# A vision-transformer layer: new prologue, and the second attention's 192 channels split as 128 + 64

## The edit

It does four things. (1) The first tile of x and the patch bias are loaded on ScalarE's queue, beside the patch weights on SP's, both in two halves with a semaphore each, and every large weight of the front has its own semaphore. (2) Twelve dummy products on a tile of zeros run before the first product, and the other dummy products read zeros too, are more in number at the start, and stand in other places. (3) The second attention's channels stand as 128 + 64 instead of 96 + 96: the q, k and v products take five fp16 products instead of six; keys and queries of the last 64 channels stand twice, on partitions 0 to 63 and 64 to 127, one copy for each half of the mixed heads; the bias is a pair of fp16 rows in a product of its own; GpSimd makes no keys any more, VectorE makes ten of the twelve full ones, ScalarE the rest. (4) The lists of calls of all engines are ordered anew.

```diff
-WARM = (12, 4, 4, 6, 10)
+START_FILL = 12
...
-        mw_f, mp_f = sb("mw_f", [HALF, 2, 3 * DIM]), sb("mp_f", [HALF, 2, DIM])
+        mw_f, mp_f = sb("mw_f", [P, 2, MW]), sb("mp_f", [HALF, 2, DIM])
...
-        mix1_in, mix2_in = sb("mix1_in", [HALF + 1, 2, HEADS]), sb("mix2_in", [HALF + 1, HEADS])
-        wl_c, mix2_f = sb("wl_c", [HALF, 2, HEADS]), sb("mix2_f", [HALF + 1, HEADS, MC2])
+        mix1_in, mix2_in = sb("mix1_in", [P, HEADS + H6]), sb("mix2_in", [HALF + 1, HEADS])
+        wl_c, mix2_f = sb("wl_c", [P, HEADS + H6]), sb("mix2_f", [HALF + 1, HEADS, MC2])
+        bias_in, bias_hi, less_hi = sb("bias_in", [REST, H6]), sb("bias_hi", [REST, H6], F16), sb("less_hi", [REST, 1])
+        bias_rows, ones_rows = sb("bias_rows", [REST, H6, TOKENS], F16), sb("ones_rows", [REST, P], F16)
...
+        warm_in = sb("warm_in", [P, 2 * DIM], F16)
...
-        y_hi, y_lo = hi_lo("y", [HALF, 2, P])
-
-        mq_f, mk_f = sb("mq_f", [HALF + 1, 2, P]), sb("mk_f", [HALF, P])
-        mkw = sb("mkw", [HALF + 1, 2, HEADS, P])
+        y_hi, y_lo, y_rest = (sb(f"y_{n}", [P, P], F16) for n in ("hi", "lo", "rest"))
+
+        mq_f = sb("mq_f", [P, 2, P])
+        mkw, mkw_rest = sb("mkw", [P, HEADS, P]), sb("mkw_rest", [P, H6, P])
...
-        BACK_LOADS = 3 + H6 + 1 + HEADS + 1
-        front_loaded, back_loaded = sem("front_loaded"), sem("back_loaded")
-        GROUPS = [(sem("wp_loaded"), 1), (sem("wq_loaded"), 1), (sem("wkv_loaded"), 2), (front_loaded, 3), (back_loaded, BACK_LOADS)]
-        LOADED = [GROUPS[g] for g in (0, 1, 2, 2, 3, 3, 4, 4, 4, 3)]
+        BACK_LOADS = 3 + FULL + 2 * (HEADS - FULL) + 4 + HEADS + 1
+        back_loaded = sem("back_loaded")
+        first_loaded = [sem(f"first_loaded{j}") for j in range(2)]
+        single = [(sem(f"{n}_loaded"), 1) for n in ("wq", "wk", "wv", "wo", "w1", "w2")]
+        LOADED = [(first_loaded[1], 2)] + single[0:5] + [(back_loaded, BACK_LOADS)] * 3 + single[5:]
...
-            load_x(0, 0)
-            load_weight(0, wp_f[:, :, :], w_patch)
-            sp.dma_start(rows_b[:, 0:DIM], row_vectors[0:DIM].partition_broadcast(P)).then_inc(patch_bias_loaded, 16)
+            for j in range(2):
+                sp.dma_start(wp_f[:, HB * j:HB * (j + 1), :], w_patch[:, HB * j:HB * (j + 1), :]).then_inc(first_loaded[j], 16)
...
-            for j in range(H6):
-                sp.dma_start(mix1_in[D2 * j:D2 * (j + 1), :, :], w_l[j].partition_broadcast(D2)).then_inc(back_loaded, 16)
-            sp.dma_start(mix1_in[HALF:HALF + 1, 0, :], b_l.partition_broadcast(1)).then_inc(back_loaded, 16)
+            for j in range(FULL):
+                sp.dma_start(mix1_in[D2 * j:D2 * (j + 1), 0:HEADS], w_l[j].partition_broadcast(D2)).then_inc(back_loaded, 16)
+            for b in range(2):
+                for j in range(HEADS - FULL):
+                    first_row = b * REST + D2 * j
+                    sp.dma_start(mix1_in[first_row:first_row + D2, HEADS:], w_l[FULL + j, b * H6:(b + 1) * H6].partition_broadcast(D2)).then_inc(back_loaded, 16)
+                for n in range(2):
+                    row = b * BIAS_STEP + n
+                    sp.dma_start(bias_in[row:row + 1, :], b_l[b * H6:(b + 1) * H6].partition_broadcast(1)).then_inc(back_loaded, 16)
...
-            def key_blocks(t, done, prev):
-
-                pool.wait_ge(S["mk_ready"], done)
-                if isinstance(prev, int) and prev == 0:
-                    pool.wait_ge(mix_ready, 1)
-                freed(pool, S["mixed_done"], prev)
-                keys, weights = keys_by_head(mk_f[:, :], 1, slice(H6, HEADS))
-                nc.gpsimd.tensor_tensor(mkw[0:HALF, 1, H6:HEADS, :], keys, weights, ALU.mult).then_inc(S["mkw_pool_ready"], 1)
...
-                hi_part(S["tr3_done"], bank(b1_psum, 0, 2 * P)[0:HALF], S["mv_done"], S["y_hi_ready"], flat(y_hi[:, :, :]), done, prev)
+                act.wait_ge(S["tr3_done"], done)
+                freed(act, S["mv_done"], prev)
+                nc.scalar.activation(y_hi[:, :], b1_psum[:, 0, 0:P], ACT.Copy)
+                nc.scalar.activation(y_rest[0:REST, :], b1_psum[0:REST, 0, P:2 * P], ACT.Copy).then_inc(S["y_hi_ready"], 1)
...
-                hi_part(S["mv_done"], b1_psum[0:HALF, 1, 0:P], S["mkw_pool_ready"], S["mk_ready"], mk_f[:, :], done, prev)
+                act.wait_ge(S["mv_done"], done)
                 if isinstance(prev, int) and prev == 0:
                     act.wait_ge(mix_ready, 1)
                 freed(act, S["mixed_done"], prev)
                 for g in range(H6):
-                    last = nc.scalar.activation(mkw[0:HALF, 1, g, :], b1_psum[0:HALF, 1, 0:P], ACT.Identity, scale=wl_c[:, 1, g:g + 1])
+                    nc.scalar.activation(mkw_rest[:, g, :], b1_psum[:, 1, 0:P], ACT.Identity, scale=wl_c[:, HEADS + g:HEADS + g + 1])
+                act.wait_ge(S["mq_ready"], done)
+                for g in range(LEFT, HEADS):
+                    last = nc.scalar.activation(mkw[:, g, :], b1_psum[:, 0, 0:P], ACT.Identity, scale=wl_c[:, g:g + 1])
                 last.then_inc(S["mkw_act_ready"], 1)
...
+                nc.scalar.dma_start(x_f[:, 0, HB * j:HB * (j + 1), :], x[0, :, HB * P * j:HB * P * (j + 1)].rearrange("p (a m) -> p a m", m=P)).then_inc(first_loaded[j], 16)
+            nc.scalar.dma_start(rows_b[:, 0:DIM], row_vectors[0:DIM].partition_broadcast(P)).then_inc(patch_bias_loaded, 16)
...
+            act.wait_ge(vectors_loaded, 16 * 4)
+            weight_hi(4, w1_hi[:, :, :], w1_f[:, :, :])
...
+            nc.vector.memset(warm_in[:, :], 0.0).then_inc(warm_ready, 1)
             nc.vector.memset(ident[:, :], 0.0).then_inc(to_fill_zeroed, 1)
-            nc.vector.memset(mix1_in[:, :, :], 0.0).then_inc(to_fill_zeroed, 1)
...
+            def split_bias():
+
+                dve.wait_ge(less_hi_set, 1)
+                for b in range(2):
+                    nc.vector.memset(less_hi[b * BIAS_STEP:b * BIAS_STEP + 1, :], 0.0)
+                nc.vector.tensor_copy(bias_hi[:, :], bias_in[:, :]).then_inc(bias_hi_ready, 1)
+                dve.wait_ge(bias_hi_ready, 1)
+                shape = [REST, H6, TOKENS]
+                nc.vector.scalar_tensor_tensor(out=bias_rows[:, :, :], in0=bias_hi[:, :].unsqueeze(2).to_broadcast(shape), scalar=less_hi[:, 0:1],
+                                               in1=bias_in[:, :].unsqueeze(2).to_broadcast(shape), op0=ALU.mult, op1=ALU.add).then_inc(bias_row_ready, 1)
...
-                lo_part(S["y_hi_ready"], S["y_lo_ready"], flat(y_lo[:, :, :]), bank(b1_psum, 0, 2 * P)[0:HALF], flat(y_hi[:, :, :]), done)
+                dve.wait_ge(S["y_hi_ready"], done)
+                nc.vector.tensor_tensor(y_lo[:, :], b1_psum[:, 0, 0:P], y_hi[:, :], ALU.subtract)
+                nc.vector.tensor_tensor(y_rest[REST:P, :], b1_psum[0:REST, 0, P:2 * P], y_rest[0:REST, :], ALU.subtract).then_inc(S["y_lo_ready"], 1)
...
-                keys, weights = keys_by_head(b1_psum[0:HALF, 0, 0:P], 0, slice(0, HEADS))
-                nc.vector.tensor_tensor(mkw[0:HALF, 0, :, :], keys, weights, ALU.mult).then_inc(S["mkw_left_ready"], 1)
-                nc.vector.tensor_scalar(flat(mq_f[0:HALF, :, :]), b1_psum[0:HALF, 0, P:3 * P], WEIGHT_DOWN, None, ALU.mult).then_inc(S["mq_ready"], 1)
+                shape = [P, LEFT, P]
+                nc.vector.tensor_tensor(mkw[:, 0:LEFT, :], b1_psum[:, 0, 0:P].unsqueeze(1).to_broadcast(shape),
+                                        wl_c[:, 0:LEFT].unsqueeze(2).to_broadcast(shape), ALU.mult).then_inc(S["mkw_left_ready"], 1)
+                nc.vector.tensor_scalar(flat(mq_f[:, :, :]), b1_psum[:, 0, P:3 * P], WEIGHT_DOWN, None, ALU.mult).then_inc(S["mq_ready"], 1)
...
-                    nc.tensor.matmul(bank(psum, 0, 2 * DIM), wqkv_hi[:, 0, 0, 0:P], wqkv_hi[:, 0, 0, 0:2 * DIM], start=True, stop=True)
+                    nc.tensor.matmul(bank(psum, 0, 2 * DIM), warm_in[:, 0:P], warm_in[:, :], start=True, stop=True)
...
             def patch(t, done, prev):
-                if isinstance(prev, int) and prev == 0:
-                    pe.wait_ge(LOADED[0][0], 16)
-                pe.wait_ge(S["x_loaded"][t % 2], 16 * (t // 2 + 1))
+                if t > 0:
+                    pe.wait_ge(S["x_loaded"][t % 2], 16 * ((t + 1) // 2))
                 freed(pe, S["v_ready"][0], prev)
                 freed(pe, S["v_ready"][1], prev)
                 for a in range(BLOCKS):
+                    if t == 0 and a % HB == 0:
+                        pe.wait_ge(first_loaded[a // HB], 32)
                     last = fp32_product(bank(a1_psum, 0, DIM), x_f[:, t % 2, a, :], wp_f[:, a, :], a == 0, a == BLOCKS - 1)
...
             def mqkv(t, done, prev):
                 weights_ready("mw", prev)
                 pe.wait_ge(S["y_lo_ready"], done)
                 for place, n in enumerate((2, 0, 1)):
-                    last = by_channel(b1_psum[0:HALF, 0, place * P:(place + 1) * P], mw_hi, mw_lo, n * HALF, HALF, y_hi, y_lo)
```

(128 more changed lines are left out.)

387 lines of the change are left out of this document (182 added, 205 removed).

## The computation

```python
# x: 16 images, 64 tokens each, DIM = 192, HEADS = 12
t = patches(x) @ w_patch + b_patch
t = softmax(q @ k.T * 64 ** -0.5) @ v @ w_out + b_out + t    # q, k, v = layernorm(t) @ w_qkv, 12 heads of 64
h = gelu(layernorm(t) @ w_ff1 + b_ff1) @ w_ff2 + b_ff2 + t

# second attention, 12 heads of d = 16 (this part changes its layout)
qkv = (layernorm(h) @ W_qkv)                                  # W_qkv: 192 x 576
attn = einsum('bhnd,bhmd->bhnm', q * d ** -0.5, k)
attn = softmax(einsum('bhnm,hg->bgnm', attn, W_l) + b_l)      # heads mixed before the softmax
attn = einsum('bhnm,hg->bgnm', attn, W_w) + b_w               # and behind it
attn = attn + lamb * (3 * (attn - I) @ attn + attn)
h = h + (attn @ v) @ W_proj + b_proj
out = h + int8_linear(layernorm(h), weight_t) * scale + bias
```

## The kernel as it stood

| | before |
|---|---|
| median of 3 runs | 284.02 us (280.17 to 285.03) |
| the profiled execution | 279.65 us, span 277.9 us |
| PE / PEld busy | 255.1 us (92%) / 205.7 us (74%) |
| DVE / ACT / POOL busy | 183.0 (66%) / 135.6 (49%) / 87.6 (32%) us |
| mean granted TensorE clock | 0.994 |

### Its profile

How to read it: one execution, slowest core, us unless ns; L and a number is a source line. 1 busy time by engine, 2 the same in 40 slices (tenths; PEclk the granted TensorE clock), 3 DMA queues, 4 the chain that set the end, 5 groups by cost and what they waited for, 6 DMA issues and landing times.

```text
span 277.9 us, 8669 instructions
## 1 busy us (share of the span) xinstructions
PE 255.1 (92%) x3620; PEld 205.7 (74%) x3620; DVE 183.0 (66%) x415; ACT 135.6 (49%) x319; POOL 87.6 (32%) x146
## 2 busy tenths in 40 slices
PE   2798988999999999999999999999999998889886
PEld 2466786887897888968897789688967877665563
DVE  4438479657884875769568867786779747446314
ACT  1263448359363754656477346554647448231020
POOL 1100440416532361227235324342416233322401
PEclk9999999999999999999999999999999999998999
DMA  6994100100010002000200000000000000000000
GB/s 184 401 373 87 46 13 4 59 4 2 11 48 2 4 1 75 2 4 0 73 2 2 1 17 2 5 1 17 2 4 0 17 2 4 14 4 0 17 1 14
DMA packets 5195, 10.54 MB, mean 38 GB/s; under 512 B 1380, under 2 KB 2628, under 8 KB 5156
## 3 DMA queue, kind: packets, MB, share of 16 engines
q1 hardware_dynamic: 5156, 9.99, 10.9%
HBM read 9.20 MB, written 0.79 MB: 36 GB/s over the span
## 4 chain that ended last, share of the span: by engine, by line
PE 62%; issue 15%; DVE 10%; POOL 7%; ACT 3%; DMA 1%; SPq 0%; POOLq 0%; DVEq 0%; ACTq 0%
PE b_psum L931 13%; PE a_psum L931 10%; PE a_psum L968 10%; PE b_psum L1114 7%; PE a_psum L1009 3%; POOL p L316 2%; PE b_psum L1139 2%; PE b_psum L1123 2%; POOL p L351 2%; PE b_psum L1097 2%; PE a_psum L926 1%; DMA wp_f<-in_w_patch 1%; PE a_psum L928 1%; PE a_psum L927 1%; PE b_psum L958 1%
## 5 line engine op out<-in xcount | busy, mean ns | idle before, releaser
L300 POOL TENSOR_TENSOR ve<-mv,eps_c 128x1 f32<-128x1 f32 x32 | 6.1, 190 | 86.8 <-DVE mv L649 86.8
L316 POOL TENSOR_TENSOR p<-e,row_inv 128x768 f32<-128x768 f32 x8 | 11.8, 1474 | 46.0 <-DVE row_inv L720 46.0
L931 PE MATMUL a_psum<-wp_f,x_f 128*128 128x192 f32 x96 | 19.1, 353 | 5.4 <-DMA wp_f<-in_w_patch 5.2
L1114 PE MATMUL b_psum<-mkw,mq_f 97*64 97x384 f32 (+1 forms) x128 | 23.7, 513 | 0.3 <-issue 0.3
L931 PEld LDWEIGHTS a_psum<-wp_f,x_f 128*128 128x128 f32 x96 | 17.5, 208 | 5.7 <-issue 5.6
L968 PE MATMUL a_psum<-h1s_hi,wqkv_hi 128*128 128x128 f16 x96 | 21.1, 220 | 0.0
L968 PE MATMUL a_psum<-h1s_hi,wqkv_lo 128*128 128x128 f16 x96 | 21.0, 219 | 0.0
L968 PE MATMUL a_psum<-h1s_lo,wqkv_hi 128*128 128x128 f16 x96 | 21.0, 219 | 0.0
L968 PE MATMUL a_psum<-h1s_rest,wqkv_hi 128*128 128x128 f16 x96 | 21.0, 219 | 0.0
L968 PE MATMUL a_psum<-h1s_rest,wqkv_lo 128*128 128x128 f16 x96 | 21.0, 219 | 0.0
L344 POOL TENSOR_TENSOR mkw<-mk_f,wl_c 96x768 f32<-96x768 f32 x8 | 11.7, 1467 | 22.0 <-ACT mk_f L454 22.0
(11 more groups left out here) (168 smaller groups left out, 795.8 us busy)
## 6 DMA issues: line engine op xcount, KB each, us to landing
x_f<-in_x SPq DMA_DIRECT2D x8, 384.0 KB, 3.2
wqkv_f<-in_w_qkv SPq DMA_DIRECT2D x3, 768.0 KB, 8.2
w_f<-in_w_ff SPq DMA_DIRECT2D x1, 768.0 KB, 10.0
out_h<-res SPq DMA_DIRECT2D x8, 96.0 KB, 1.6
wp_f<-in_w_patch SPq DMA_DIRECT2D x1, 576.0 KB, 4.0
wo_f<-in_w_out SPq DMA_DIRECT2D x1, 576.0 KB, 8.8
w_f<-in_w_ff SPq DMA_DIRECT2D x1, 576.0 KB, 11.5
mw_f<-in_mw_qkv SPq DMA_DIRECT2D x1, 432.0 KB
```

The costliest lines, as they stand in the source:

```text
L300: nc.gpsimd.tensor_tensor(ve[:, :], mv[:, 1:2], eps_c[:, :], ALU.add).then_inc(ve_ready, 1)
L316: nc.gpsimd.tensor_tensor(p1[:, :, :].rearrange("p (a b) m -> p b a m", b=2), e1_banks, inv.to_broadcast([P, 2, PAIRS, TOKENS]), ALU.mult) ...
L931: return nc.tensor.matmul(dst, a, b, start=first, stop=last)
L1114: last = nc.tensor.matmul(mixed[toks, b, :, :], mq_f[0:rows, half, toks], mkw[0:rows, half, b * H6:(b + 1) * H6, toks], start=(half == 0), ...
```

## Expected

The first tile's chain was taken to bound the prologue, and TensorE, busy 39.59 of 40 us, the steady state. 284.0 - 4 (prologue) - 4.5 (products) = 275.5, half a microsecond off for the tail: 275 us, range 269 to 281.

## On the chip

The kernel now needs 3.5% less time.

| | before | after |
|---|---|---|
| median (runs) | 282.29 us (4: 280.17 to 285.03) | 271.59 us (4: 270.02 to 273.13) |
| ratio, 95% interval | | 0.9645 [0.9528, 0.9762] |
| profiled execution, its span | 279.65 us, 277.9 us | 272.22 us, 270.4 us |
| PE / PEld busy | 255.1 / 205.7 us | 250.4 / 199.5 us |
| DVE / ACT / POOL busy | 183.0 / 135.6 / 87.6 us | 180.8 / 139.0 / 76.5 us |

The kernel is 3.5% faster. A second sample of the same changed kernel gave 271.49 us beside 280.48 (ratio 0.9711 [0.9659, 0.9763]). Medians and ranges take in all executions, while the ratios leave out slow ones, over 1.5% above the fastest of the same kernel, so a ratio can differ a little from that of the medians.

What follows compares the result with a forecast made beforehand.

Steps and rivals of the forecast that it cites:

- The prologue saves 4 us: Start of the kernel, bound by the first tile's chain: of about 5 us gained, 4 were counted as kept.
- The faster patch product brings 2.1 us: Prologue: products on zeros ahead bring TensorE to its fast level, so the patch product's 4.18 us shrinks, which gives 2.1 us.
- Halved loads bring 0.5 more: Prologue: the patch product waits 5.24 us for its data; halving the loads gives perhaps 0.5 us more.
- The first transpose no longer stands behind dummies that wait for a weight, 2 to 3 us: Prologue: dummies needing no weight end before the first tile's transpose has its input, which gains 2 to 3 us more.
- About 1 us of this is lost again to the front's weights: Prologue: part of 5 us is lost as query, key and value weights must still land and be split; 4 counted.
- The layout takes 0.75 us of products from each tile: Steady state, second attention: narrower q, k, v save 0.35 us and mixed scores 0.4, for each of 8 tiles.
- q and k: Second attention's q and k products: 20 in place of 24, at 0.056 us each, save 0.22 us a tile.
- v: Second attention's narrower v part: saves at most as much as q and k's 0.22 us, say 0.35 together.
- The mixed scores: Second attention: from about 2.8 us, half (1.4) stays, plus bias 0.3 and last 64 channels 0.4 to 0.7: 0.4 less.
- Of TensorE's saved time 4.5 us reach the end: Whole kernel: TensorE loses 6 us over 8 tiles, not regained in full where it waits at the ends, so 4.5.
- The strongest way to the other side: Each tile TensorE waits 1.5 us for ScalarE's late keys and the prologue stays weight-bound: 287 us; slower given 0.04.
- The tail gains 0.5 us by its shorter key chain: End of the kernel: the tail's key chain loses a GpSimd step, which takes half a microsecond off.

## Afterwards

### Why the prediction was right, and which of its steps missed

The forecast was 275 us (269 to 281), faster by over 2%. The kernel takes 271.6 us against 282.3, 3.5% less, and a second sample of it 2.9% less. Two causes of about equal size carry this. The first is the new prologue: put alone into the old kernel it took the time from 280.4 to 275.3 us (1.6% by the ratio, interval 0.2 to 2.9%), and its 4.5 us of lead stayed whole from the first tile's values to the last tile. In the whole change 2.1 of these are lost again right behind the first tile's values. The second is the new layout of the second attention together with the order of calls that suits it: from the end of the first tile's first part to that of the last tile's, the kernel takes 183.1 us instead of 186.2, 3.1 less, where the layout saves 3.8 us of TensorE's products. At an equal granted clock (1.000) the prologue alone took 273.2 and 273.7 us, and the whole change, with the one call behind those 2.1 us moved back, 269.4 to 269.9: 3.8 us for layout and order. The parts don't add up by themselves: the layout alone in the old order gained nothing (280.6 against 280.4 us).

The profiled executions are 7.5 us apart, near the forecast's sum of 9, and part of that is luck. The prologue was forecast at 4 and keeps 2.3, the products at 4.5 and bring 3.1 up to the last tile and 0.5 behind it; 1.3 us come from a granted clock that was lower at the end of the execution before, which the forecast did not have.

- **The prologue saves 4 us: right up to the first tile's values.** Their copy came 4.4 us earlier.
- **The faster patch product brings 2.1 us: this step failed. Halved loads bring 0.5 more: right, with the second queue that came with them.** The product did go from 4.18 to 2.25 us behind products on zeros. But what follows it waits for the patch bias, which landed at 9.0 us: the embedding started at 9.0 instead of 9.5. Without the twelve dummies at the start the product took 4.18 us again and started at 4.79 instead of 5.24 with the halved loads, and the embedding started at 9.1. So the loads brought 0.45 us and the faster product 0.1. The dummies did bring the first transpose and the first values 1.2 us forward by the products behind the patch, but the kernel took 271.25 us without them, no more than with them, since there the wait for the late weight was missing. The forecast followed the product and did not ask what else its reader waits for.
- **The first transpose no longer stands behind dummies that wait for a weight, 2 to 3 us: right.** It moved from 14.95 to 11.40 us, 3.55 us, and as the patch part brought 0.5 to 0.6, 3.0 us of that are this step's.
- **About 1 us of this is lost again to the front's weights: not there.** From the transpose to the first values the lead grew from 3.55 to 4.4 us. The loss came behind them and from another weight: at the end of the first tile's first part only 2.3 of the 4.4 us were left. ScalarE had its cut of the second attention's weight ahead of the copy of the first tile's probabilities. The cut waited until 29.6 us for a semaphore shared with 33 small loads, issued in 14.4 us, 0.44 us each on average, and TensorE waited 2.12 us for the copy; the granted clock of 30 to 40 us was 0.83. With only that call moved behind the copy, the 2.1 us came back and held up to the last tile, and the kernel took 269.9 us. The Trainium skill, "Perfetto Trace Analysis", section "What 'DMA-bound' means", names an issuing engine whose track is solid with DMA work as a limit apart from the data movement; by that rule, the trace agrees: the queue issued almost without a gap from 12.0 to 26.4 us, 14.4 us for 33 loads of under 1 KB.
- **The layout takes 0.75 us of products from each tile: mis-sized, 0.54 measured.** q and k were right (0.23 against 0.22), and v brought 0.08 and not 0.13. The mixed scores were forecast at 0.4 less and came out at 0.23 less, 2.51 against 2.74 us: the old form was near its forecast of 2.8, the 128 channels took 1.45 us and the bias 0.26, both as forecast, but the last 64 channels took 0.80 us where 0.4 to 0.7 was estimated.
- **Of TensorE's saved time 4.5 us reach the end: 3.6 did.** Of 3.8 us saved between the first and the last tile 3.1 show, because TensorE is busy 39.8 of 40 us there, and in this order no new wait takes them; the last tile's own products add 0.5.
- **The strongest way to the other side, TensorE waiting for ScalarE's late keys, exists.** It doesn't happen in the new order, but it does in the old one: with the layout alone, ScalarE waited 1.12 us for the query copy, the copy behind it was late, TensorE stood still for 1.56 us at that place, and its idle time from 140 to 200 us went from 0.55 to 3.63 us. Such waits, this being the longest one found there, ate the whole gain of the layout.
- **The tail gains 0.5 us by its shorter key chain: 2.1 in the two profiled executions, and the cause is another.** At an equal granted clock of 0.96 in the tail it lasted 40.7 to 40.8 us with the old layout and 40.3 to 40.4 with the new one, and the last tile's shorter products (0.5 us) explain that; no gain of the key chain is seen beside them. Another 1.3 us are the last tile's mixed scores, 4.01 us at a granted clock of 0.67 before against 2.51 at 1.00 after. The new prologue and order may favour the higher clock: 14 of 21 executions with the new prologue had a mean of 1.000, and none of 31 with the old one; but with the old layout put back it was none of 4, and no run shows why.

What stays open is how much the new order would be worth without the layout. With the old layout put back under the new order the kernel took 293.5 us, as GpSimd's keys came late (9.8 us of waits of TensorE for them) and the granted clock fell; another place for that step wasn't tried.

### What to carry to other kernels

A faster step at the head of a chain is worth only what its reader's other inputs allow: here dummies made the first product 1.9 us shorter, and its reader, held by a bias of 96 KB that was third on its queue, started 0.1 earlier. A semaphore shared by a big weight and many small loads makes the weight as late as the last of them, so a call that waits for it belongs behind everything on its engine that another engine is waiting for. Work taken from the busiest engine becomes time only if the order of the other engines is made anew for it: one and the same layout was worth nothing in the old order and, together with a new one, 3 us up to the last tile.

### What the runs showed of the hardware that was not expected

- Four products on quarters of the array (64 rows by 64 columns, 384 columns of f32 each) took 0.80 us, while a pair on two halves with 128 rows took 0.72 us (1.45 for two pairs). Four quarters thus cost little more than one pair: they overlap nearly in full, yet not wholly.
- A small load costs its queue as much as a large one can: SyncE's queue took 0.44 us to issue the weight of 704 KB at 10.55 us, and 14.4 us, 0.44 us each on average, for 33 loads of under 1 KB behind it (8 of them took 4.48 us, 12 others 4.04).
- A late start can cost less than it seems: in the run of the layout alone the patch product began 1.9 us later (7.15 against 5.24 us), but the twelve dummies behind it took 2.12 us instead of 4.02, and the first transpose started at 14.31 us, earlier than the 14.95 of the kernel before.
- A wait of TensorE can cost more than its length: in the two executions in which TensorE stood still for 2.12 and 2.69 us around 30 us, the granted clock then fell to 0.50, the lower of its two levels (1.2 and 2.4 GHz): from 32 to 35 us in the one, from 34 to 36 in the other, where the steps of the output projection lay 0.16 us apart instead of 0.08. With the weight cut moved back there was no such wait, and the clock stayed at 1.00 from 30 to 40 us.
